# Graph attention on one core: the batch cut into 24 slots, with an own order of work on each engine

## The edit

The common list is gone. A batch is 24 slots of two units each, and every engine has its own order within a slot.

- TensorE in slot s: scores of units 2s and 2s+1, turn of unit 2s-2, one chunk of mixing (from slot 3 on), turn of unit 2s-1, then at most two jobs (`MID`, `END`). Before, the two turns of two steps stood behind a job or an x transpose each, with one chunk of mixing ahead of the second.
- ScalarE in slot s: exponential of unit 2s, copy of the first half of the turned unit 2s-2, exponential of unit 2s+1, copy for unit 2s-1. Before, the copy of an older unit stood ahead of the exponential of each step.
- VectorE in slot s: both masks first, then a division (in even slots), both copies, then what belongs to the jobs.
- `prob` has four buffers in place of three; the context and the small tiles of the layer norm have room for two groups.
- Four v products at the start of a batch and the last output product go to banks that are free then. The end of a batch has seven products of the next batch between the last turns, the last mix and the output products; two (`k 0 0` and `q 0 0`) move up into slots 21 and 22.

```diff
+SLOTS = 24
+EARLY_V = tuple(("v", n, 0) for n in range(4))
+MID = {1: ("v", 4, 0), 2: ("v", 6, 0), 3: ("v", 7, 0), 4: ("q", 0, 1), 5: ("q", 1, 1), 7: ("q", 2, 1), 8: ("q", 0, 2),
+       9: ("p", 0, 0), 10: ("q", 1, 2), 11: ("p", 1, 0), 12: ("q", 2, 2), 14: ("q", 0, 3), 15: ("p", 2, 0),
+       16: ("q", 1, 3), 17: ("p", 3, 0), 18: ("q", 2, 3), 23: ("p", 4, 0)}
+MID_NEXT = {19: ("x", 1, 0), 20: ("x", 3, 0), 21: ("k", 0, 0), 22: ("q", 0, 0)}
+END = {1: ("v", 5, 0)}
+END_NEXT = {18: ("x", 0, 0), 19: ("x", 2, 0), 20: ("x", 4, 0), 21: ("x", 5, 0), 22: ("x", 6, 0), 23: ("x", 7, 0)}
+TAIL = (("k", 0, 1), ("k", 1, 0), ("k", 1, 1), ("k", 2, 0), ("k", 2, 1), ("q", 1, 0), ("q", 2, 0))
+def mix_at(s):
+    if s < 3:
+        return None
+    return ((s - 3) // 2, 0) if s % 2 else ((s - 4) // 2, 1)
...
-        prob = sb("prob", [P, 3, S], F32)
+        prob = sb("prob", [P, 4, S], F32)
...
 # TensorE
+            def misc(b, job, with_next):
+                prior = misc_jobs[with_next][misc_jobs[with_next].index(job) - 1]
+                if job == EARLY_V[2]:
+                    pe.wait_ge(sum_done, b * TT + 7)
+                elif prior[0] == "p":
+                    pe.wait_ge(sum_done, b * TT + (prior[1] + 9))
+                else:
+                    pe.wait_ge(job_out, jobs_through(b, prior))
...
             def body(b, with_next):
+                scores(b, 0)
+                for n, job in enumerate(EARLY_V):
...
+                for s in range(1, SLOTS):
+                    mid, end, mixing = mid_job(s, with_next), end_job(s, with_next), mix_at(s)
+                    scores(b, s)
+                    turn(b, 2 * s - 2)
+                    if mixing:
+                        mix(b, *mixing)
+                    turn(b, 2 * s - 1)
+                    if mid:
+                        misc(b, mid, with_next)
+                    if end:
+                        misc(b, end, with_next)
+                mix(b, PAIRS - 2, 1)
+                turn(b, UNITS - 2)
+                if with_next:
+                    tail_job(b, 0)
+                else:
+                    misc(b, ("p", 5, 0), with_next)
+                turn(b, UNITS - 1)
+                if with_next:
+                    tail_job(b, 1)
+                    tail_job(b, 2)
+                mix(b, PAIRS - 1, 0)
+                mix(b, PAIRS - 1, 1)
+                if with_next:
+                    misc(b, ("p", 5, 0), with_next)
+                    for n in range(3, 7):
+                        tail_job(b, n)
+                misc(b, ("p", 6, 0), with_next)
+                pe.wait_ge(copied[0], b * UNITS + (UNITS + 1))
+                run(b, ("p", 7, 0))
...
 # ScalarE
             def body(b, with_next):
+                for s in range(SLOTS):
+                    mid, end, mixing = mid_job(s, with_next), end_job(s, with_next), mix_at(s)
+                    exponential(b, 2 * s)
+                    if s:
+                        copy_first(b, 2 * s - 2)
+                    exponential(b, 2 * s + 1)
+                    if mixing and mixing[1] == 1:
+                        context_high(b, mixing[0])
+                    if s:
+                        copy_first(b, 2 * s - 1)
+                    if mid and mid[0] in "qkx":
+                        high_part(b, mid)
+                    if end and end[0] == "x":
+                        high_part(b, end)
...
 # VectorE
             def body(b, with_next):
+                for s in range(SLOTS):
+                    mid, end, mixing = mid_job(s, with_next), end_job(s, with_next), mix_at(s)
+                    mask_scores(b, 2 * s)
+                    mask_scores(b, 2 * s + 1)
+                    if s == 0:
+                        for job in EARLY_V:
+                            add_v_bias(b, job)
+                        continue
+                    if mixing and mixing[1] == 1:
+                        divide(b, mixing[0])
+                    copy_second(b, 2 * s - 2)
+                    copy_second(b, 2 * s - 1)
...
```

More of the change, by code:

```diff
@@ L62, in start_steps @@
     return [("weight", 1)] + x_jobs + [("weight", 0), ("weight", 2)] + jobs[:1] + [("weight", 3)] + jobs[1:]
[L65 to L114, removed]
@@ new lines, with mid_job, end_job, batch_jobs @@
+TAIL = (("k", 0, 1), ("k", 1, 0), ("k", 1, 1), ("k", 2, 0), ("k", 2, 1), ("q", 1, 0), ("q", 2, 0))
+def mid_job(s, with_next):
+    return MID.get(s) or (MID_NEXT.get(s) if with_next else None)
+def end_job(s, with_next):
+    return END.get(s) or (END_NEXT.get(s) if with_next else None)
+def batch_jobs(with_next):
+    jobs = list(EARLY_V)
+    for s in range(1, SLOTS):
+        jobs += [job for job in (mid_job(s, with_next), end_job(s, with_next)) if job]
+    return jobs + (list(TAIL) if with_next else [])
@@ L130, in graph_attention @@
     start_jobs = [("x", n, 0) for n in range(TT)] + first
-    loop_jobs = [("v", n, 0) for n in range(TT)] + [("q", n % 3, 1 + n // 3) for n in range(9)] + start_jobs
+    loop_jobs = [j for j in batch_jobs(True) if j[0] != "p"]
     loop_splits = [j for j in loop_jobs if j[0] != "v"]
+    misc_jobs = {w: [j for j in batch_jobs(w) if j not in TAIL and j not in EARLY_V or j == ("v", 2, 0)]
+                 + [("p", 5, 0), ("p", 6, 0)] for w in (False, True)}
     x_tiles = x.rearrange("b (t p) h -> b p t h", p=P)
@@ L234, in splits_through, with score_bank, turn_bank @@
             return jobs_through(b, job, start_jobs, loop_splits)
[L236 to L242, removed]
+        def score_bank(bank):
+            return score_ps[:, bank // 2, (bank % 2) * 512:(bank % 2) * 512 + 512]
+        def turn_bank(half):
+            return turn_ps[:, half].rearrange("p i q -> p (i q)")
         def job_bank(b, job):
-            if job in first or b is None:
-                bank = score_bank(job) if job in first else job[1] % 4
-                return score_ps[:, bank // 2, (bank % 2) * 512:(bank % 2) * 512 + 512]
+            if b is None:
+                return score_bank((first.index(job) + 3) % 4 if job in first else job[1] % 4)
+            if job in TAIL:
+                return score_bank(TAIL.index(job) % 4)
+            if job in EARLY_V:
+                return (turn_bank(1), context_ps[:], misc_ps[:], turn_bank(0))[job[1]]
+            if job == ("p", TT - 1, 0):
+                return turn_bank(0)
             return misc_ps[:]
@@ L261, in vector_normalises @@
         def vector_normalises(group, with_next):
-            return group == 2 or not with_next
+            return not with_next and group == 3
         def scale_rows(engine, group):
@@ L298, in _ @@
                 sp.sem_inc(stored[g], 16)
-            def body(b, with_next):
[L301 to L326, removed]
@@ new lines, in load_adjacency, with spread @@
+            def load_adjacency(b, group, qt):
+                sp.wait_ge(mask_done, b * 8 + (2 * group + qt + 1))
+                sp.dma_start(adj_in[:, qt, :], adj_rows[bass.ds(b * S + ((group + 1) * GQ + qt * P), P), :]
+                             ).then_inc(adj_loaded[qt], 16)
+            def spread(b, pair):
+                sp.wait_ge(inv_done, b * PAIRS + (pair + 1))
+                sp.wait_ge(context_done, b * PAIRS + (pair + 1))
+                sp.dma_start(spread_dram[pair % 2].rearrange("c p -> p c"), inv_sum[:, pair % 2, :],
+                             allow_slow_non_contiguous=True).then_inc(spread_out[pair % 2], 16)
+                sp.wait_ge(spread_out[pair % 2], b * (8 * PAIRS) + 16 * (pair // 2 + 1))
+                for head in range(2):
+                    src = spread_dram[pair % 2, 2 * head:2 * head + 2, :].rearrange("c p -> (c p)")
+                    sp.dma_start(inv_rows[64 * head:64 * head + 64, pair % 2, :],
+                                 src.partition_broadcast(64)).then_inc(spread_in[pair % 2], 16)
@@ new lines, in store @@
+            def store(b, group):
+                sp.wait_ge(normalised, b * TT + (2 * group + 6))
+                sp.dma_start(out_tiles[b, :, 2 * group:2 * group + 2, :],
+                             res[:, 2 * group:2 * group + 2, :]).then_inc(stored[group], 16)
+            def body(b, with_next):
+                for s in range(SLOTS):
+                    if s % 6 >= 4 and (s // 6 < 2 or with_next):
+                        load_adjacency(b, s // 6 + 1, s % 6 - 4)
+                    if s % 2 == 1:
+                        spread(b, s // 2)
+                    if s == 9 and with_next:
@@ L347, in _ @@
         def _(pe):
-            pe.sem_inc(turned[1], 3)
+            pe.sem_inc(turned[1], 4)
             pe.sem_inc(mixed, 2)
-            pe.sem_inc(projected, 1)
+            pe.sem_inc(projected, 4)
             def three_products(dst, pieces):
@@ new lines, in project_out @@
+            def project_out(b, n):
+                group, tile = n // 2, n % 2
+                if tile == 0:
+                    pe.wait_ge(context_lo_done, b * PAIRS + (3 * group + 4))
+                tok = slice(tile * P, (tile + 1) * P)
```

(253 more changed lines are left out.)

272 lines of the change are left out of this document (44 added, 228 removed).

## The computation

```
for each of 8 batches:           # x: [1024, 384], adj: [1024, 1024], 6 heads of 64
    q, k, v = x @ Wq + bq, x @ Wk + bk, x @ Wv + bv
    scores  = q @ k.T / sqrt(64) + where(adj, 0, -9e15)      # per head
    ctx     = softmax(scores) @ v
    x       = layernorm(x + ctx @ Wf + bf)                   # no scale, no shift
```

## Baseline

| what | value |
|---|---|
| time, median of 3 (lowest to highest) | 1660.63 us (1660.24 to 1669.08) |
| the profiled execution: its time / its span | 1661.63 us / 1659.7 us |
| TensorE (PE) busy | 1533.7 us, 92% |
| VectorE (DVE) busy | 1012.7 us, 61% |
| ScalarE (ACT) busy | 809.5 us, 49% |
| GpSimd (POOL) busy | 344.6 us, 21% |
| mean granted TensorE clock | 0.979 of full |

### Profiler output for the unedited kernel

How to read it: one execution, slowest core, us unless ns; L and a number is a source line. 1 busy time by engine, 2 the same in 40 slices (tenths; PEclk the granted TensorE clock), 3 DMA queues, 4 the chain that set the end, 5 groups by cost and what they waited for, 6 DMA issues and landing times.

```text
span 1659.7 us, 31769 instructions
## 1 busy us (share of the span) xinstructions
PE 1533.7 (92%) x11088; PEld 1164.0 (70%) x11088; DVE 1012.7 (61%) x1900; ACT 809.5 (49%) x1461; POOL 344.6 (21%) x656
## 2 busy tenths in 40 slices
PE   7999989999899989999898998989989999898994
PEld 6777777776767668676676766757667676686773
DVE  5666656675567645667565674656745666565773
ACT  4555525554355533555345553455533555344551
POOL 1222122221222211222112221122211222121111
PEclk9999999999999999999999999999999999999998
DMA  3111101111021110211102111021110211101111
GB/s 118 41 29 27 27 24 52 18 30 26 21 55 26 27 26 11 55 27 26 26 15 52 27 26 26 15 52 27 26 26 12 55 27 26 26 14 17 26 21 26
DMA packets 95510, 51.16 MB, mean 31 GB/s; under 512 B 56704, under 2 KB 95360, under 8 KB 95360
## 3 DMA queue, kind: packets, MB, share of 16 engines
q1 hardware_dynamic: 95360, 49.12, 12.4%
HBM read 36.31 MB, written 12.78 MB: 30 GB/s over the span
## 4 chain that ended last, share of the span: by engine, by line
PE 58%; DMA 18%; issue 11%; DVE 8%; SPq 2%; ACT 1%; POOL 1%; DVEq 0%; ACTq 0%; POOLq 0%
DMA spread_dram<-inv_sum 15%; PE score_ps L422 13%; PE turn_ps L433 12%; PE context_ps L448 12%; PE misc_ps L355 6%; PE misc_ps L357 5%; PE misc_ps L356 5%; DMA inv_rows<-spread_dram 2%; DVE prob L589 2%; PE score_ps L355 1%; PE score_ps L356 1%; PE score_ps L357 1%; SPq L315 1%; PE misc_ps L375 1%; DVE var_eps L627 1%
## 5 line engine op out<-in xcount | busy, mean ns | idle before, releaser
L589 DVE CUSTOM_DVE_ANT_0 prob<-score_ps,mask 128x1024 f32<-128x1024 f32 x384 | 467.6, 1219 | 159.7 <-PE score_ps L422 152.0
L525 ACT ACTIVATE prob<-prob,row_min 128x1024 f32<-128x1024 f32 x384 | 439.4, 1144 | 59.1 <-DVE row_min L589 56.2
L433 PE MATMUL turn_ps<-ident,prob 128*128 128x128 f32 x3072 | 414.9, 277 | 2.6 <-DVE prob_t L598 2.4
L518 ACT ACTIVATE prob_t<-turn_ps 128x512 f32<-128x512 f32 x384 | 229.3, 597 | 379.7 <-PE turn_ps L433 372.3
L433 PEld LDWEIGHTS turn_ps<-ident,prob 128*128 128x128 f32 x3072 | 341.3, 141 | 88.1 <-issue 42.7
L448 PE MATMUL context_ps<-prob_t,v_all 128*64 128x256 f32 x3072 | 378.3, 390 | 26.2 <-DVE context L609 26.2
L598 DVE COPY prob_t<-turn_ps 128x512 f32<-128x512 f32 x384 | 264.2, 688 | 160.1 <-PE turn_ps L433 156.1
L448 PEld LDWEIGHTS context_ps<-prob_t,v_all 128*64 128x64 f32 x3072 | 207.2, 138 | 146.4 <-issue 42.7
L709 POOL TENSOR_TENSOR context_lo<-context,context_hi 128x256 fp32r<-128x256 f32 x96 | 70.3, 732 | 1120.3 <-ACT context_hi L536 1119.4
L422 PE MATMUL score_ps<-k_hi,q_hi 64*128 64x512 f32 x768 | 140.6, 444 | 19.4 <-DVE row_min L589 19.2
L536 ACT ACTIVATE context_hi<-context 128x256 fp32r<-128x256 f32 x96 | 39.8, 415 | 225.5 <-DVE context L609 177.5
(11 more groups left out here) (61 smaller groups left out, 1821.5 us busy)
## 6 DMA issues: line engine op xcount, KB each, us to landing
x_in<-in_x_dram SPq DMA_DIRECT2D x32, 384.0 KB, 5.7
inv_rows<-spread_dram SPq DMA_DIRECT2D x192, 64.0 KB, 3.8
out_dram<-res SPq DMA_DIRECT2D x32, 384.0 KB, 3.6
adj_in<-in_adj_dram SPq DMA_DIRECT2D x64, 128.0 KB, 3.3
spread_dram<-inv_sum SPq DMA_DIRECT2D x96, 2.0 KB
prob_t<-in_L_gnn_Wk_dram SPq DMA_DIRECT2D x1, 576.0 KB, 4.2
prob_t<-in_L_gnn_Wq_dram SPq DMA_DIRECT2D x1, 576.0 KB, 7.2
prob_t<-in_L_gnn_Wv_dram SPq DMA_DIRECT2D x1, 576.0 KB, 7.6
```

The costliest lines, as they stand in the source:

```text
L433: last = pe.transpose(turn_ps[:, half, i, :], prob[:, u % 3, kt * P:(kt + 1) * P], ident[:])
L518: nc.scalar.activation(prob_t[:, pair % 2, head, 0:4, qt * P:(qt + 1) * P], turn_ps[:, 0], ACT.Copy).then_inc(copied[0], 1)
L525: nc.scalar.activation(prob[:, t % 3, :], prob[:, t % 3, :], ACT.Exp, scale=-1.0, bias=row_min[:, t % 4:t % 4 + 1], accum_out=row_sum[:, t ...
L589: nc.vector.tensor_tensor_reduce(prob[:, t % 3, :], score_ps[:, t % 2, :], mask[:, qt, :], 1.0, HUGE, ALU.add, ALU.min, row_min[:, t % 4:t ...
```

## On the chip

New time over old: 1.0507, so slower.

The changed kernel took 1750.09 us (median of 10, 1742.38 to 1760.25) beside 1665.97 us for the kernel before (median of 10): a ratio of 1.0507, 95% interval 1.0479 to 1.0535. It is slower by about 84 us. The profiled execution took 1756.01 us.

What follows compares the result with a forecast made beforehand. TensorE was taken to bound the kernel, busy 1533.7 of 1659.7 us. The sum 1661 + 141 + 60 - 76 = 1786 us, less some 30, gave 1755 us, 8 times in 10 between 1685 and 1810 us.

Steps and rivals of the forecast that it cites:

- The chain inside a slot: Each slot: mask, exponential, then ScalarE's copy must finish before the second turn, which can start about 5.05 us after scores.
- TensorE's own path: Each slot: scores 1.6 us, a turn 0.96 and a mixing chunk 1.9 bring TensorE to the second turn after 4.45 us.
- the stall: Ahead of the second turn: some 0.6 us in each of 21 slots, 2.5 us each in slots 1 and 2.
- The term: All new waits ahead of second turns: 17.6 us a batch, 141 us in all.
- Two jobs after each other in one bank: In seven slots the second job waits about 1.1 us for the bank to be emptied: 8 us a batch, some 60 us.
- The 30 us taken off for small waits: Some 30 us off the sum, since parts of the old small waits lie in the same places as new ones.
- 76 us of old waits: Waits removed: 29.9 us for output products, 26.2 us for the division ahead of a mix, perhaps 20 us of smaller ones.
- The reading behind it: TensorE's 126 us of idle time were said to lie mostly where batches meet.
- The way to the other side: Second turn finds its bank free and batch ends become dense: about 1605 us; faster by over 0.5% given 0.14.

Runs made afterwards that it cites:

- the job bank free: Changed kernel with ScalarE's and VectorE's copies moved earlier, plus a slot's second job between first turn and mixing (not slot 18), its bank emptied earlier: 1562.51 us, ratio 0.9423.

## Afterwards

### Why the prediction was right

The main cause of the slowdown is a wait that the change put into nearly every slot. ScalarE takes the exponential of the new unit before it copies the turned older unit out of its bank, and VectorE takes both new masks before its copy; TensorE's second turn needs those two banks. In the changed kernel TensorE waits 131.4 us ahead of turns, against 2.6 us before. Putting ScalarE's copy ahead of the exponential and VectorE's copy between the masks, and nothing else, cut these waits to 8.5 us and the time from 1.05 to 0.995 of the kernel before.

- The forecast was 1755 us (1685 to 1810), slower; measured were 1750.1 us. The mechanism that carried it was the one that the runs showed.
- The chain inside a slot was forecast to let the second turn start 5.05 us after the scores; in the trace after it starts at 714.18 - 709.17 = 5.01 us. TensorE's own path was forecast as 4.45 us and was 4.56, so the stall is 0.45 and not 0.6 us in such a slot. In slot 2, which has no mixing, it is 2.33 us against a forecast of 2.5. The term was sized 141 us and measured 131.4. What it left out: in slots with a division VectorE's copy comes later than ScalarE's, which adds 10.3 us in 31 slots, mostly 0.20 us each.
- Two jobs after each other in one bank were forecast to cost 60 us, 1.1 us each time. The second job waited 46.7 us in all where it is an x transpose and 5.2 us where it is a v product: 51.9 us in 49 waits, 1.06 us each. The price was right, and there were fewer such pairs (the last batch transposes no x).
- The 30 us taken off for small waits that were already there were a guess. The kernel before waited 16.7 us ahead of x transposes and 2.6 us ahead of turns, 19.3 us.
- The change was forecast to remove 76 us of old waits: 29.9 ahead of an output product, 26.2 ahead of a mix that needs a division, and some 20 us of smaller ones. In the trace after, the first two and 19.2 us ahead of scores are gone, 75.3 us. The reading behind it, that TensorE's 126 us of idle time lie mostly where batches meet, was wrong. In the first seven batches of the kernel before, 40.5 us of idle time lie between the start of slot 23 and the next batch, and 48.6 us in the slots. Of the 26.2 us, 23.1 us lie in slots 7 and 9, in the middle of a batch, and the 19.2 us lie in slots too. The ends became 70 us shorter, from 44.1 to 34.1 us, seven times, but only 29 us of that is idle time; the rest is TensorE's busy time, which grew by about as much in the slots.
- The terms as measured give 131.4 + 51.9 - 75.3 - 19.3 = 88.7 us, and TensorE's idle time grew by 89.2 us. As forecast they gave 95 us. That the sum came so close is in part luck: the new waits were sized 18 us too high, and 11 us too much were taken off.
- The way to the other side, masks early enough or mixing long enough for the second turn to find its bank free, fell short by the 0.45 us above. It was close: moving the job of a slot ahead of its second turn, with the orders of ScalarE and VectorE untouched, cut the waits ahead of turns from 131.4 to 38.5 us and the time to 1.017 of the kernel before (1.010 to 1.025).

The time follows TensorE's idle time from kernel to kernel: 215.2 us as changed (ratio 1.051), 206.3 with VectorE's move alone (1.052), 156.7 with ScalarE's alone (1.028), 135.9 with a job between the turns (1.017), 105.3 with both (0.995), 57.1 with both and the second job of a slot moved away from the first (0.942). The kernel before has 126.0 us. What stays open is part of the last step, since busy time of TensorE fell with it too, by 11.7 us.

### What to carry to other kernels

When each engine gets its own order, write down for each buffer that the busiest engine will need again what stands ahead of its release in the other engines' orders; a copy that is ready and frees a bank belongs ahead of an operation that still waits for a result of this step. Here that one place per engine decided between 1.05 and 0.995. An engine at 45% busy can hold up one at 88%: ScalarE was idle for 4.23 us right before the exponential that delayed the copy.

The Trainium skill, page "Perfetto Trace Analysis", section "Optimization Strategy", says that consistent bubbles on the engine that should be saturated can mean that there isn't enough SBUF or PSUM for the next tile. The bubble of 0.45 us is of that kind, a bank not yet free; no run here gave it another bank, and an earlier release by order alone cut the waits ahead of turns from 131.4 to 8.5 us.

### What the runs showed of the hardware that was not expected

- The same matmuls have different busy times from kernel to kernel: 1537.5 us as changed, 1515.6 us with both moves and 1503.9 us with the job bank free as well, at mean granted clocks of 0.986, 0.989 and 0.988 of full speed. The clock does not follow this order, and no run here separated the cause.
- The trip of the denominators through DRAM is long for its size: in the trace after, 2 KB are sent off at 699.88 us and the reading back is issued at 708.69 us, 8.8 us later; the queue that issues both waits 820.1 us for such writes in 89 waits, 9.2 us each. The 384 KB loads of x land 6.7 us after their issue in the same trace (median).
- These rows also explain the longest wait that is left on TensorE ahead of a turn, 4.9 us with the job bank free as well. There the second reading back was issued at 504.22 us and landed at 514.75 us. The division began at 514.84 us, ScalarE's copy behind it at 515.62 us, and the turn at 516.34 us. The trace lists this division's wait without a releaser, as it does 10 of them (24.6 us in all), beside 10 that it puts down to these rows (32.5 us). The 6.2 us with a job between the turns and most of the 26.2 us ahead of a mix in the kernel before have the same source: the divisions there began 0.02 to 0.09 us after their rows had landed. Why that reading back took 10.5 us, beside a median of 3.9 us in the trace after, no run here shows.
